# Masked k instead of masked q, units in pairs, mask copied by ScalarE, probabilities in fp32

**Profile.** How to read it: one execution, slowest core, us unless ns; L and a number is a source line. 1 busy time by engine, 2 the same in 40 slices (tenths; PEclk the granted TensorE clock), 3 DMA queues, 4 the chain that set the end, 5 groups by cost and what they waited for, 6 DMA issues and landing times.

```text
span 111.2 us, 2870 instructions; the slowest of 8 cores (104.9 to 111.2 us)
## 1 busy us (share of the span) xinstructions
PE 97.1 (87%) x1135; PEld 74.3 (67%) x1135; DVE 77.7 (70%) x212; ACT 57.2 (51%) x126; POOL 49.8 (45%) x60
## 2 busy tenths in 40 slices
PE   6798899999999992899699479289999998999990
PEld 2265689889887881788588367125677877678680
DVE  0579796379597999949965949977449268457561
ACT  4226640656599999307406465134703383975520
POOL 8300034062347999142285669915434053932710
PEclk9999955699999999679959655955555999999999
DMA  2999999710000000000000000000000000001001
GB/s 72 203 198 318 258 401 364 231 43 9 0 6 3 0 6 0 0 6 0 0 0 6 0 3 0 0 0 0 9 0 0 0 0 6 0 0 47 6 0 47
DMA packets 2445, 6.23 MB, mean 56 GB/s; under 512 B 288, under 2 KB 1472, under 8 KB 2176
## 3 DMA queue, kind: packets, MB, share of 16 engines
q1 hardware_dynamic: 2144, 5.65, 17.0%
q10 hardware_dynamic: 288, 0.40, 1.5%
HBM read 5.79 MB, written 0.26 MB: 54 GB/s over the span
## 4 chain that ended last, share of the span: by engine, by line
PE 62%; DVE 25%; DMA 5%; issue 3%; ACT 1%; SPq 1%; DVEq 0%; ACTq 0%
PE bank L569 10%; PE bank L536 9%; PE bank L431 9%; PE bank L442 8%; PE bank L551 5%; PE bank L412 5%; DMA x_all<-in_x 5%; PE bank L491 5%; DVE shifted_sb L945 3%; PE bank L354 3%; DVE qm_lo L907 2%; DVE rowmax L936 2%; PE bank L461 2%; PE bank L377 2%; DVE qm_hi L913 1%
## 5 line engine op out<-in xcount | busy, mean ns | idle before, releaser
L281 POOL TENSOR_TENSOR p_lo<-p_f,p_hi 128x512 f16<-128x512 f32 x16 | 18.5, 1157 | 24.7 <-ACT p_f L708 24.2
L293 POOL TENSOR_TENSOR gh_lo<-ghid,gh_hi 128x512 f16<-128x512 f32 x12 | 14.0, 1178 | 19.3 <-ACT gh_hi L768 15.3
L936 DVE TENSOR_REDUCE rowmax<-bank 128x8 f32<-128x512 f32 x16 | 11.0, 686 | 9.3 <-PE bank L431 9.2
L442 PE MATMUL bank<-first_sb,shifted_sb 128*128 128x128 f32 x64 | 12.5, 327 | 4.2 <-DVE shifted_sb L945 4.2
L1096 DVE TENSOR_TENSOR ghid<-bank,hid 128x512 f32<-128x512 f32 x16 | 10.8, 688 | 7.3 <-PE bank L551 4.5
L431 PE MATMUL bank<-k_hi,qm_hi 32*128 32x64 f16 x128 | 14.0, 194 | 1.2 <-DVE qm_lo L907 1.0
L431 PEld LDWEIGHTS bank<-k_hi,qm_hi 32*128 32x128 f16 x128 | 11.6, 96 | 4.4 <-issue 3.2
L431 PE MATMUL bank<-k_lo,qm_hi 32*128 32x64 f16 x128 | 13.9, 193 | 0.0
L431 PE MATMUL bank<-k_hi,qm_lo 32*128 32x64 f16 x128 | 13.8, 193 | 0.0
L707 ACT ACTIVATE p_hi<-bank 128x512 f16<-128x512 f32 x16 | 9.6, 600 | 7.2 <-PE bank L442 7.1
L760 ACT ACTIVATE hid<-bank 128x512 f32<-128x512 f32 x16 | 9.5, 596 | 6.3 <-PE bank L536 6.3
(11 more groups left out here) (140 smaller groups left out, 244.7 us busy)
## 6 DMA issues: line engine op xcount, KB each, us to landing
mask_sb<-in_mask SPq DMA_DIRECT2D x4, 512.0 KB, 10.6
ew<-in_keys SPq DMA_DIRECT2D x1, 1024.0 KB, 11.8
ew<-in_values SPq DMA_DIRECT2D x1, 1024.0 KB, 15.0
x_all<-in_x SPq DMA_DIRECT2D x2, 128.0 KB, 4.1
lam_in<-in_lam_rows SPq DMA_DIRECT2D x1, 256.0 KB, 11.3
spread<-in_spread SPq DMA_DIRECT2D x1, 256.0 KB, 15.3
out<-x_all SPq DMA_DIRECT2D x2, 128.0 KB, 1.7
first_sb<-in_ctx_first ACTq DMA_DIRECT2D x1, 194.0 KB, 3.2
```

The costliest lines, as they stand in the source:

```text
L281: nc.gpsimd.tensor_tensor(p_lo[n % PR][:, :], p_f[n % PR][:, :], p_hi[n % PR][:, :], ALU.subtract).then_inc(low_ok, 1)
L293: nc.gpsimd.tensor_tensor(gh_lo[n % FR][:, :], ghid[n % FR][:, :], gh_hi[n % FR][:, :], ALU.subtract).then_inc(gh_low_p, 1)
L442: mm = pe.transpose(pt_ps[n % 2][:, a * P:(a + 1) * P], shifted_sb[n % PR][:, a, :], ident)
L936: nc.vector.tensor_reduce(rowmax[n % PR][:, :], sc_ps[n % 2][:, :].rearrange("p (a k) -> p a k", k=S), AX.X, ALU.max).then_inc(maxed, 1)
```

**Timings so far.**

| of the profile | value |
|---|---|
| median of 3 runs; span of the profiled execution | 111.24 us; 111.2 us |
| busy PE, DVE, ACT, POOL | 97.1, 77.7, 57.2, 49.8 us |
| chain that ended last | PE 62%, DVE 25%, DMA 5% |
| in the chain: L431, L442, L412, L354, L907 + L913 | 9%, 8%, 5%, 3%, 3% |
| row maxima L936, shift L945 (DVE), 16 each | 686 ns, 686 ns |
| projection of k L377 in the chain, 4 fp32 products of 256 columns | 1.71 us |
| exponentials on ACT, 16 to fp16 (L707) | 600 ns each |
| low parts on POOL, 16 (L281) | 1157 ns each |
| granted clock 30 to 40 us, 72 to 80 us, 90 to 111.2 us | 1.00, 0.53, 1.00 |

**Task.**

```
xn = layernorm(x)
q, k, v = xn @ W_q, ctx @ W_k, ctx @ W_v      # q1, q2, k1, k2: 16 heads of 8
s1 = q1 k1^T / sqrt(8) + mask;  s2 = q2 k2^T / sqrt(8) + mask
out = (softmax(s1) - lam * softmax(s2)) @ v   # lam: one number for each head
out = out / rms(out) * rms_scale * 0.2
x = x + out @ W_o
y = layernorm(x);  gates = top4(sigmoid(y @ sel^T))
x = x + sum_e gate_e * relu(y @ keys_e) @ values_e
```

**Patch.**

- Score rows are now batch and token (2 x 64), and the columns heads and keys. k is stored four times with all heads but one zeroed: for the first tile by ScalarE, GpSimd and VectorE, for the rest by DMA within SBUF into zeroed tiles. q has no masked copies.
- A score product has 32 rows, 64 output partitions and 256 columns. Units go in pairs, whose products use two row groups and two column halves of the array in turn. Scores have a ring of four banks, and the maxima and shifts of a pair are one instruction each.
- The mask is copied into the banks by ScalarE.
- There is one exponential, to fp32; v is fp32 too, so that attending has one pass of fp32 products instead of three of fp16.
- The context and the selectors arrive transposed. The output projection is two products over the whole array for a chunk. The last two feed-forward steps go down in fp32.
- The products with zeros in the loop are gone, and all orders are written anew.

Removed lines of the functions printed above are left out of the diff.

```diff
...
+            def load_heads(s):
+                sp.wait_ge(k_lo_ok, s + 1)
+                sp.wait_ge(heads_zero, s)
+                for e in range(NG):
+                    sp.dma_start(k_heads[s][e::NG, e, :, :, :], k_parts[s][e::NG, :, :, :]).then_inc(kh_in[s], 16)
             sp.dma_start(x_all[:, tiles(0), :], x[:, tiles(0), :]).then_inc(x_in[0], 16)
...
+            sp.dma_start(consts_sb[:, :], consts).then_inc(consts_in, 16)
+            sp.dma_start(mask_sb[:, 0, 0:8, :], mask[:, 0, 0:8, :]).then_inc(mask_half_in, 16)
+            sp.dma_start(ctx_last_sb[:, :], ctx_last).then_inc(ctx_last_in, 16)
             sp.dma_start(x_all[:, tiles(1), :], x[:, tiles(1), :]).then_inc(x_in[1], 16)
...
+            sp.dma_start(mask_sb[:, 0, 8:16, :], mask[:, 0, 8:16, :]).then_inc(mask_in[0], 16)
+            load_heads(1)
             sp.dma_start(mask_sb[:, 1, :, :], mask[:, 1, :, :]).then_inc(mask_in[1], 16)
+            load_heads(2)
+            sp.dma_start(mask_sb[:, 2, :, :], mask[:, 2, :, :]).then_inc(mask_in[2], 16)
             sp.dma_start(lam_in[:, :], lam_rows.to_broadcast([P, 4 * H * DH])).then_inc(lam_in_s, 16)
...
             sp.dma_start(ew[:, 0:KW], keys).then_inc(keys_in, 16)
...
             sp.dma_start(wo_sb[:, :], w_out).then_inc(wo_in, 16)
+            sp.dma_start(sel_sb[:, :], sel_cols).then_inc(sel_in, 16)
+            sp.dma_start(mask_sb[:, 3, :, :], mask[:, 3, :, :]).then_inc(mask_in[3], 16)
             sp.dma_start(ew[:, KW:], values).then_inc(values_in, 16)
...
             sp.dma_start(spread[:, :], spread_in).then_inc(spread_in_s, 16)
             for c in range(NC):
...
+            def one_head_high(e):
+                pool.wait_ge(k_hi_ok, 1)
+                pool.wait_ge(consts_in, 16)
+                nc.gpsimd.tensor_scalar(k_heads[0][:, e, 0, :, :], k_parts[0][:, 0, :, :], head_cols[:, e:e + 1], None,
+                                        ALU.mult).then_inc(kh_pool, 1)
...
+            def zero_product(ps, columns=UW):
+                return pe.matmul(ps[:, 0:columns].rearrange("p (a c) -> p a c", c=P), zeros[:, :],
+                                 zeros[:, :].unsqueeze(1).to_broadcast([P, columns // P, P]),
+                                 start=True, stop=True, skip_group_check=True)
...
+            def scores(units):
+                i = units[0] // NG
+                c, t = divmod(i, TC)
+                s = min(i, 2)
+                pe.wait_ge(masked, units[-1] + 1)
+                if units[0] % NG == 0:
+                    pe.wait_ge(q_lo_ok, s + 1)
+                    if i == 0:
+                        pe.wait_ge(kh_act, NG - len(POOL_HEADS))
+                        pe.wait_ge(kh_pool, len(POOL_HEADS))
+                        pe.wait_ge(kh_dve, NG)
+                    elif i < 3:
+                        pe.wait_ge(kh_in[s], 16 * NG)
+                o = (i - 2) * P if i > 2 else 0
+                for h in range(2):
+                    for ql, part in ((q_hi, 0), (q_hi, 1), (q_lo, 0)):
+                        for b in range(2):
+                            for u in units:
+                                rows = slice(32 * (u % NG), 32 * (u % NG) + 32)
+                                r = slice(64 * b, 64 * b + 64)
+                                mm = pe.matmul(bank[u % RING][r, h * NG * S:(h + 1) * NG * S],
+                                               ql[c][rows, h, t, b * S:(b + 1) * S],
+                                               k_heads[s][rows, :, part, h, o + b * S:o + (b + 1) * S],
+                                               start=False, stop=(part == 0 and ql is q_lo), skip_group_check=True)
+                mm.then_inc(scored, len(units))
+            def turn(n):
+                pe.wait_ge(shifted, n + 1)
+                if n >= 2:
+                    pe.wait_ge(exped, n - 1)
+                elif n == 0:
+                    pe.wait_ge(k_lo_ok, 2)
+                src = shifted_sb[n // 2 % 2][:, n % 2 * UW:(n % 2 + 1) * UW]
+                for a in range(4):
+                    mm = pe.transpose(pt_ps[n % 2][:, a * P:(a + 1) * P], src[:, a * P:(a + 1) * P], ident)
+                mm.then_inc(turned, 1)
+            def attend(n):
                 i, g = divmod(n, NG)
                 c, t = divmod(i, TC)
...
+                pe.wait_ge(exped, n + 1)
                 if g == 0:
...
+                    if t == 0:
+                        pe.wait_ge(v_ok, 2 * (c + 1))
+                    if i:
+                        pe.wait_ge(o_out, i)
                 for a in range(4):
...
+                    h, m = divmod(a, 2)
+                    o = ((g * 2 + h) * 2 + m) * 2 * VB
+                    for b in range(2):
+                        mm = pe.matmul(o_ps[64 * b:64 * b + 64, o:o + 2 * VB], p_f[n % RING][:, a * P + b * S:a * P + (b + 1) * S],
+                                       v_f[c][:, t, b, 2 * g + m, :, :].rearrange("p j v -> p (j v)"),
+                                       start=(g == 0 and a == 0), stop=True, skip_group_check=True)
                 mm.then_inc(pv_done, 1)
...
             def project_out(c):
                 pe.wait_ge(o_t_ok, c + 1)
                 if c == 0:
                     pe.wait_ge(wo_ok, 1)
...
+                for t in range(TC):
+                    mm = pe.matmul(w_ps[:, t * P:(t + 1) * P], o_t[c][:, t * P:(t + 1) * P], wo[:, :],
+                                   start=True, stop=True, skip_group_check=True)
                 mm.then_inc(wo_done, 1)
...
             def down(n):
...
                 c, s = divmod(n, FS)
                 if n == 0:
                     pe.wait_ge(ew_lo_ok, KP + VP)
...
+                    pe.wait_ge(exped, NU)
+                if s == 0 and c:
+                    pe.wait_ge(o_out, NT)
+                if full(n):
+                    pe.wait_ge(gated, n + 1)
+                else:
...
             pe.wait_ge(zeros_ok, 1)
-            keep_warm(START_WARM[0], sc_ps[0])
-            turn_ctx(0)
-            keep_warm(START_WARM[1], sc_ps[0])
-            pe.wait_ge(wk_in, 16)
-            project_k(0, 0)
+            for r in range(RING):
+                zero_product(bank[r]).then_inc(bits_set, 1)
+            for r in range(3):
+                zero_product(bank[6])
+            project_k(0)
+            project_k(1)
+            zero_product(bank[7])
             turn_x(0)
-            project_k(0, 1)
-            pe.wait_ge(wqv_in, 16)
             project_q(0)
+            turn_x(1)
+            project_q(1)
+            scores((0,))
+            scores((1,))
             project_v(0)
-            keep_warm(START_WARM[2], sc_ps[0])
-            for k in range(14):
-                scores(k)
-                turn(k - TURN_LAG)
-                attend(k - PV_LAG)
-                if k == 1:
-                    turn_ctx(1)
-                if k == 2:
-                    project_k(1, 0)
-                    project_k(1, 1)
-                    project_v(1)
-                if k == 4:
-                    turn_x(1)
-                if k == 5:
-                    project_q(1)
-                if k == 8:
-                    turn_selectors()
-            scores(14)
+            turn(0)
+            scores((2, 3))
+            turn(1)
+            attend(0)
+            project_k(2)
+            attend(1)
+            turn(2)
+            scores((4, 5))
+            turn(3)
+            attend(2)
+            project_v(1)
+            attend(3)
+            turn_x(2)
+            scores((6, 7))
+            turn(4)
+            turn(5)
+            project_q(2)
+            attend(4)
+            attend(5)
+            scores((8, 9))
+            turn(6)
+            turn(7)
+            attend(6)
+            attend(7)
+            scores((10, 11))
+            turn(8)
+            turn(9)
+            attend(8)
+            attend(9)
+            scores((12, 13))
+            turn(10)
+            turn(11)
+            attend(10)
+            attend(11)
             turn_heads(0)
-            attend(11)
+            scores((14, 15))
+            turn(12)
             project_out(0)
             turn(13)
-            scores(15)
             attend(12)
+            attend(13)
             turn(14)
-            attend(13)
...
+            def copy_mask(units):
+                i, g = divmod(units[0], NG)
+                if units[0] < RING:
+                    act.wait_ge(bits_set, units[-1] + 1)
+                else:
+                    act.wait_ge(shifted, units[-1] - RING + 1)
+                if units[0] == 0:
+                    act.wait_ge(mask_half_in, 16)
+                elif i == 0 and g == 2 or i and g == 0:
+                    act.wait_ge(mask_in[i], 16)
+                w = len(units)
+                src = mask_sb[:, i, NG * g:NG * (g + w), :].rearrange("p (u e) k -> p u (e k)", u=w)
+                nc.scalar.copy(score_banks(units).rearrange("p (u h w) -> p u h w", u=w, h=2),
```

(178 more changed lines are left out.)

809 lines of the change are left out of this document (267 added, 542 removed).

**Estimate beforehand.** TensorE was taken to bound the kernel up to the last scores at about 60 us. Pairs gain 6 to 12 us, masking and stalls 5 us, less 1 to 2 us: about 15 us, for 96 us, range 88 to 107 us.

**After the run.** Change in run time: +9.9%.

The changed kernel takes 121.67 us (median of 4 runs, 120.71 to 122.38), beside 110.87 us for the kernel before on the same chip: a ratio of 1.0985, with a 95% interval of 1.0831 to 1.1139. It is slower by about 11 us, where 15 us of gain were forecast. The profiled execution has a span of 120.6 us on its slowest core and 113.2 to 120.6 us over all.

What follows compares the result with a forecast made beforehand.

Steps and rivals of the forecast that it cites:

- Nothing for the feed-forward part, which is almost the same work: Feed-forward part after attention: the forecast added no gain or loss for it, taking its work as almost unchanged.
- 5 us for masking and stalls that go: Masking of q on VectorE, partly in the chain, and stalls: their removal was forecast to gain 5 us.
- The price of a pair of units: Attention on TensorE: a pair was to fall from 4.3 to 2.8 to 3.5 us, 6 to 12 us over eight pairs.
- k's detour through DMA and for fewer warming products: Loss subtracted from the gain: 1 to 2 us for k's DMA path and fewer products of zeros together.
- The sum: Whole kernel: 6 to 12 us for pairs, plus 5 us, less 1 to 2 us, taken as about 15 us gain.
- tiles of the array that don't overlap: Attention scores: 2.3 to 4.8 us more per pair, about 120 us; no own chance, 0.11 for any slower outcome.
- sign of the overlap: Kernel before: 0.18 us per 128-column fp32 product on array halves, under 0.21 us on the whole array, suggested tiles overlap.

**Why the prediction was wrong.**

The main cause of the measured outcome is the new order of the work, not its amount. The new order in two places cost 11.5 us: with both put back, and all else of the change kept, the kernel takes 110.17 us in place of 121.67 us. (They ran on two chips, whose kernels before took 112.91 and 110.87 us; counted from these, the two places cost 13.5 us.)

- **"Nothing for the feed-forward part, which is almost the same work" failed**, and is the step that turned the sign. The work is almost the same indeed, but its order is not: TensorE's list has the first product down ahead of the second chunk's output projection, and VectorE's has the second chunk's head roots ahead of the first gate product. From the first spread of gates to the last product down it takes 37.8 us in place of 30.2 us (medians of eight cores). The old order of this part put back alone gives 115.07 us, 6.6 us less; the new order put alone into the kernel before costs 5.8 us (118.68 us beside 112.91 us). Both runs move the part's whole list, so they show the cost of the order and not that of these two moves alone.
- **"5 us for masking and stalls that go" failed.** The masking went, but a new stall came: the turning of the first chunk's heads waited for GpSimd, which made the low parts of expert weights (2.23 us) ahead of the head sums. TensorE stood 4.7 us at that one wait on the slowest core. With the head sums moved ahead of the weights besides, 4.9 us more came back.
- **The price of a pair of units was right as work and wrong as time.** The forecast was 2.8 to 3.5 us. At full clock the pair's work on TensorE is 0.78 us of scores, 1.09 us of turning and 1.11 us of attending, 2.98 us. But from the start of one pair's scores to the next it is 3.83 us in the late pairs, on the five cores that had full clock there, since a pair makes a round over VectorE and ScalarE. Counted in the same way, two units took 4.7 us before at full clock (2.34 us from one unit's scores to the next), so a pair gained 0.8 us. At the lower clock a pair takes 5.2 to 5.5 us, which is longer than before, and 6.6 to 7.5 us where a projection of the second chunk falls in it (4.3 to 5.1 us at full clock).

The round at full clock, in the timeline of core 0 of the changed kernel:

```profile
37.85 0.41 PE L428 MATMUL sc<-k_heads,q_hi 32*64 32x256 f16 x8 [0.27 <-ACT sc L689]
...
38.63 1.09 PE L442 MATMUL bank<-consts_sb,shifted_sb 128*128 128x128 f32 x8
...
39.82 0.39 ACT L732 COPY os_all<-bank 128x288 f32<-128x288 f32 x1
...
40.24 0.35 DVE L962 RECIPROCAL linv<-os_all 128x32 f32<-128x32 f32 x1 [2.40 <-ACT os_all L732]
...
40.35 1.11 PE L458 MATMUL bank<-v_f,p_f 128*64 128x18 f32 x32 [0.63 <-ACT os_all L732]
40.51 1.16 DVE L937 TENSOR_REDUCE rowmax<-sc 128x16 f32<-128x1024 f32 x1
40.58 1.05 ACT L689 COPY sc<-mask_sb 128x1024 f32<-128x1024 f32 x1
...
41.68 0.41 PE L428 MATMUL sc<-k_heads,q_hi 32*64 32x256 f16 x8 [0.21 <-ACT sc L689]
```

The scores of one pair are done at 38.7 us, but VectorE's maximum of them (L937) starts at 40.5 us, because VectorE had first to take a reciprocal of sums that ScalarE copied late (L732), and stood idle for 2.40 us. The next scores wait for ScalarE's mask copy (L689), which follows the exponentials.

- **The clock was priced too low.** The prediction took 1 to 2 us back for k's detour through DMA and for fewer warming products together. Measured granted clocks are 0.771 of full in the mean over the cores after (rather less, as the record is too high on two of them), and 0.877 before; and the kernel before without its products of zeros takes 117.92 us beside 111.39 us, 6.5 us more. But the clock is not what made the kernel slower than before: products of zeros brought it back to 0.865, and the time only from 121.67 to 120.09 us. With both orders mended, two placings of zeros left it at 111.55 and 110.02 us. How much attention would gain at full clock throughout stays open. An estimate: from the first pair's scores to the seventh's the kernel with both orders mended takes 33.2 us (median of the cores, 30.1 to 37.0), and the six intervals as they stand at full clock in one kernel or another (4.11, 4.81, 4.25, 5.12, 3.83 and 3.83 us) add up to 26.0 us, so about 7 us at most.
- **A wait that the prediction does not name: the third tile's mask.** Cores that are at full clock early come to it before its transfer lands. On core 5 of the changed kernel ScalarE's copy of the mask (L689) waits 2.55 us for it, TensorE's attending (L458) then 3.86 us, that pair takes 7.8 us in place of 5.1 us, and the clock is at 0.50 from 35 to 72 us, behind the wait:

```profile
32.06 1.02 ACT L689 COPY sc<-mask_sb 128x1024 f32<-128x1024 f32 x1 [2.55 <-DMA mask_sb<-in_mask]
...
33.55 1.11 PE L458 MATMUL bank<-v_f,p_f 128*64 128x18 f32 x32 [3.86 <-ACT os_all L732]
```

  With both orders mended and zeros ahead of the first scores it is 3.32 and 4.63 us on core 6. So a faster start is spent in this wait, and no run brought the mask earlier: it stays an untested rival for the missing gain.
- **The sum was taken at its upper end.** 6 to 12 us for the pairs and 5 us for masking and stalls, less 1 to 2 us, are 9 to 16 us; the prediction goes by 15.
- **The rival that the prediction prices, tiles of the array that don't overlap (about 120 us), was not what happened.** The tiles do overlap: 24 products of 256 columns take 0.78 us, 33 ns each, where the hidden products of 256 columns on the whole array take 0.127 us each (0.76 us for six). The time of "about 120 us" was near, for a wrong reason. The prediction's own sign of the overlap, "16 fp32 products" in 2.81 us, was 16 instructions of 8 products at the lower clock (1.58 us at full clock on core 2 of the kernel before); it counts the projection of k in the same way, so the comparison holds.

The 26 us between the forecast of 96 us and the measured 121.7 us are then accounted for so. The two orders cost 11.5 us, which is all of the loss. Without them the changed kernel is at 110.2 us, near the kernel before or a little under it (2.7 us under it on its chip; with zeros at the start besides, 0.9966 of it, 0.9879 to 1.0052) and not at 96 us: its attention takes 39.5 us from first scores to turning of heads (before 41.5 us), as the pairs wait on their round where the clock is full, fill TensorE where it is low, and wait for a mask where they are early. That these hold the missing 14 us, and in what shares, was read from the traces and not shown by a run.

**What to carry to other kernels.**

Work that is left alone can still lose time when all lists are written anew: compare the milestones of both kernels by stage, and look first where the work is the same and the time isn't. In an in-order engine's list, what the next stage's longest chain needs goes ahead of what merely is ready or has slack; here a list that had a product down ahead of a projection, and the rest of its part moved to suit, cost about 6 us in either kernel. And a pair of units is not priced by its busiest engine alone: add its round over the engines, and compare that with how many are in flight.

**What the runs showed of the hardware.**

- **A busy TensorE is not always at full clock.** On core 6 of the changed kernel (windows of the trace: TensorE busy, weight loads, VectorE, ScalarE, GpSimd, granted clock, DMA share, GB/s):

```profile
20.00:30.00 10.00, 10.00 (x99) 7.58 (x99) 5.26 (x6) 3.78 (x6) 0.00 (x0) 0.50 0.20 59
```

  TensorE was busy for all of 20 to 30 us, with scores and attending on parts of the array, fp32 turns and fp32 projections, and stayed at 1.2 GHz, half of full. In the kernel before, seven of eight cores had the full 2.4 GHz from 12 to 36 us; without its products of zeros, five of eight had it up to 32 us, and three were at half clock from about 15 to 24 us. No run settles why the changed kernel's clock stayed low.
- **The record of the clock can be wrong.** On core 2 it says 1.00 from 10 to 30 us, while a turn took 1.04 us there and 0.60 us at 32.79 us. The durations decide. By the Trainium skill, page "TensorE: Matmul & The Clock Gate", section "Seeing it yourself", these records are not to be fully trusted; this trace agrees.
- **Tiles of the array run side by side**, 33 ns for a product of 256 columns as above. By the Trainium skill, page "TensorEngine Tiling (Array Packing)", section "Key Properties", different tiles can load weights and multiply in parallel; this trace agrees.
- **Products of zeros were worth 6.5 us in one kernel and 1.6 us in the other.** Leaving them out of the kernel before took it from 111.39 to 117.92 us; adding some to the changed kernel took it from 121.67 to 120.09 us, where they cost time of their own and part of what the clock gave came out in waits for VectorE, ScalarE and GpSimd.
